# Cross-attention in a perceiver layer: weight rests moved on GpSimd and VectorE

## The chip, the cores and the metric

The kernel runs on the 8 cores of one Trainium2 chip. Each core computes 4 of the 32 sequences with a copy of all weights; the cores don't talk to each other. A core has five engines that run their own queues in order and wait for each other on semaphores: TensorE (PE; its weight loads stand as PEld), VectorE (DVE), ScalarE (ACT), GpSimd (POOL) and SyncE (SP), which issues DMAs. The metric is the device time of the slowest core in microseconds.

## The reference

One layer with three parts, each added to the stream x of 32 x 64 tokens of 256 columns. The change lies in the first, the cross-attention: 16 query heads in 4 groups that share a key and value head, and keys from 128 tokens of a context beside the 64 own ones.

```python
q = (x @ wq).reshape(B, L, NUM_HEADS, HEAD_DIM)
k = (x @ wk).reshape(B, L, NUM_KV_HEADS, HEAD_DIM)
v = (x @ wv).reshape(B, L, NUM_KV_HEADS, HEAD_DIM)
q = rms_norm(q, q_norm_w)
k = rms_norm(k, k_norm_w)
k_ctx = rms_norm((h_ctx_kv @ wk_ctx).reshape(...), k_norm_w)
q = q * cos + rotate_half(q) * sin
k = k * cos + rotate_half(k) * sin
scores = jnp.einsum('blhd,bmhd->bhlm', q, k_full) * scale + mask
probs = jax.nn.softmax(scores, axis=-1)
out = jnp.einsum('bhlm,bmhd->blhd', probs, v_full)
...
x = x + _L0_xattn_ref(_layernorm(x), ctx, ...)
x = x + _L0_attn_ref(_layernorm(x), ...)      # a selective scan
x = x + _L0_ffn_ref(_layernorm(x), ...)       # self-attention, then a mixture of experts
```

## The kernel before

**Stages.** A core's 256 tokens are two tiles of 128. The stages follow each other: cross-attention (to about 117 us), the scan (to about 140), self-attention, mixture of experts. The queue of each engine is the order in which the code is written; no scheduler moves anything.

**Weights.** Products with weights run on TensorE in three passes over a high and a low part of each operand. A weight piece (128x1024) is loaded into `w_raw` by SyncE (`load`, L106), ScalarE copies it rounded into `w_high` (`round`, L110), and then VectorE or GpSimd subtracts the two and writes `w_low` (`rest`, L115). A product waits for the rest of its piece (`ready`). `w_raw`, `w_high` and `w_low` have 12 slots each. Pieces 0 to 11 are the cross-attention's (`XA_PIECES`: per group g of heads a "q", a "kv" and an "o" piece; 4 is o of group 0, 5 q and 6 kv of group 2, 7 o of group 1), later ones are the self-attention's.

**The eight steps.** The cross-attention goes over 8 steps s, a group of heads and a tile each (`XA_ORDER`; group 0 and 1 on both tiles, then 2 and 3). Each engine has a `run(s)`. Work is shifted: in step s TensorE projects q, the context's k and v, and the own k and v of step s+2, transposes the normed q and k of step s+1 and computes its scores, and finishes step s.

- ScalarE: exponentials of both batches (L457), normalisation of batch 1's probabilities (L463), the early rounds (first list of `XA_SPLITS[s]`), the copy of the transposed probabilities of batch 0 (PT0, L482), squares of q and of the context's k with their roots, the copy of the context's v (VC, L437), of q transposed (QT, L449), the high half of the output (OT, L494), the own k's square, the late rounds (second list).
- VectorE: reciprocals (L586), rope products of q (L552 to L555), its rests, the copy PT1 (L619), the norm weight on the context's k (L567), the copy of k transposed (KT, `k_copy`, L582), the low half of OT (L629), rope products of k and copies of v, the maxima of the next scores (L591).
- GpSimd: the normalisation of batch 0's probabilities (L719), in steps 0 to 2 the issue of a table's DMA (L730), `norms(s+2)`: the rope sum of q (L704), its scaling (L699), the sum of k (L712) and its scaling (L699); then its rest.
- TensorE: q of step s+2, transposes of batch 0's probabilities (`p_turn`, L837), context of step s+2, transposes of batch 1's, q transposed, values of batch 0 (L847, L848), k transposed (L815, L817), values of batch 1, own k and v of step s+2, the next scores (L828, L829), the output projection into `xa_ACC`.

Steps 6 and 7 project nothing; step 6 also normalises the scan's first tokens (`si_xn`), step 4 ends with two diagonals for the scan on VectorE (`diag`, L601).

`XA_SPLITS` holds both the rounds of ScalarE and the rests: VectorE takes the first list of a step, GpSimd the second.

```python
XA_SPLITS = [([4], [5]), ([6, 7], [8]), ([9], [10]), ([11], [12]), ([13], [14]), ([15], [16]), ([17], [18]), ([], [])]
```

Of the kernel before, what the change touches and what calls it, by code (L numbers as in the profile page):

```python
# [80 lines left out]
class Weights:  # L81
# [35 lines left out]
    def ready(self, j):  # L117

        same = sum((m in POOL_RESTS) == (j in POOL_RESTS) for m in range(j + 1))
        return (self.ready_pool if j in POOL_RESTS else self.ready_dve), same  # L120

# [167 lines left out]
XA_LAST = {g: max(s for s, (group, _) in enumerate(XA_ORDER) if group == g) for g in range(NG)}  # L289
TILE0_LAST = max(s for s, (_, t) in enumerate(XA_ORDER) if t == 0)  # L290

XA_SPLITS = [([4], [5]), ([6, 7], [8]), ([9], [10]), ([11], [12]), ([13], [14]), ([15], [16]), ([17], [18]), ([], [])]
SA_SPLITS = {h: 19 + h for h in range(HEADS - 1)}
UNITS_AHEAD = max(SA_SPLITS.values()) + 1 - ME_FIRST
ME_SPLITS = list(range(ME_FIRST + UNITS_AHEAD, PIECES))
POOL_RESTS = {1} | {j for _, by_pool in XA_SPLITS for j in by_pool} | set(SA_SPLITS.values())


def cross_attention(nc, X, xd, d, w, tables, first):
# [6 lines left out]
    with ExitStack() as ctx:  # L306
# [95 lines left out]
        def _(act):  # L402
# [57 lines left out]
            def normalise(s, b):  # L460
                act.wait_ge(rinv_full[b], s + 1)
                for pair in range(2):
                    done = act.activation(PR[b][:, pair, :], PR[b][:, pair, :], ACT.Copy, scale=rinv[b][:, pair:pair + 1])  # L463
                done.then_inc(pr_full[b], 1)
# [5 lines left out]
            def run(s):  # L470
                exps(s, 0)
                exps(s, 1)
                normalise(s, 1)
                for j in XA_SPLITS[s][0]:
                    w.round(act, j)
# [22 lines left out]
                if s == TILE0_LAST + 1:  # L498
                    first.keep(act, scan_banks[0])
                for j in XA_SPLITS[s][1]:  # L500
                    w.round(act, j)
# [23 lines left out]
        def _(dve):  # L525
# [32 lines left out]
            def project_q(s):  # L558
                bank, n = j_use["q", s]
                dve.wait_ge(J_full[bank], n + 1)  # L560
                rope(s, J[bank][:, :], 0, REP, 0).then_inc(J_dve[bank], 1)
# [17 lines left out]
            def k_copy(s):  # L579
                bank, n = t_use["k", s]  # L580
                dve.wait_ge(T_full[bank], n + 1)
                dve.tensor_copy(KT[s % 2][:], T[bank][:, 0:2 * KEYS].rearrange("p (b n) -> p b n", b=2)).then_inc(T_read[bank], 1)  # L582

            def inverse(s, b):
                dve.wait_ge(exp_full[b], 2 * s + 2)
                dve.reciprocal(rinv[b][:], rsum[b][:]).then_inc(rinv_full[b], 1)  # L586
# [6 lines left out]
            def residual(t, steps):  # L593
                dve.wait_ge(wo_done, steps)
                return dve.tensor_tensor(X[:, t, :], ACC[:, t, :], X[:, t, :], ALU.add)
# [8 lines left out]
            def run(s):  # L604
                inverse(s, 0)
                inverse(s, 1)
                if s == TILE0_LAST + 1:
                    residual(0, s).then_inc(x_full, 1)
                    dve.wait_ge(x_full, 1)
                    first.moments(dve)  # L610
                if s + 2 < XA_STEPS:
                    project_q(s + 2)
                for j in XA_SPLITS[s][0]:
                    w.rest(dve, j)
                bank, n = t_use["p", s, 1]
                dve.wait_ge(T_full[bank], n + 1)
                if s:
                    dve.wait_ge(pv_done[1], s)
                dve.tensor_copy(PT[1][:], T[bank][:, :].rearrange("p (a n) -> p a n", a=2)).then_inc(T_read[bank], 1)  # L619
                if s + 2 < XA_STEPS:  # L620
                    project_context(s + 2)
                if s == TILE0_LAST + 1:
                    first.normalise(dve)
                if s == TILE0_LAST + 2:
                    first.split(dve, scan_banks[1])
                if s + 1 < XA_STEPS:
                    k_copy(s + 1)
                dve.wait_ge(ot_hi, s + 1)
                dve.tensor_tensor(OT[:, LO].rearrange("p h (b l) -> p b h l", b=2),  # L629
                                  PO[:, :, :].rearrange("p b (h l) -> p b h l", h=REP),  # L630
                                  OT[:, HI].rearrange("p h (b l) -> p b h l", b=2), ALU.subtract).then_inc(ot_full, 1)
                if s + 2 < XA_STEPS:
                    project_kv(s + 2)
                if s + 1 < XA_STEPS:
                    maxima(s + 1)
                if s == TILE0_LAST - 1:
                    skip_diagonals()
# [34 lines left out]
            for s in range(XA_STEPS):  # L672
                run(s)
# [5 lines left out]
        def _(pool):  # L679
# [46 lines left out]
            for s in range(XA_STEPS):  # L726
                normalise(s, 0)
                if s < len(CONVERTED_TABLES):
                    table, source = CONVERTED_TABLES[s]
                    pool.dma_start(tables[table][:], d[source]).then_inc(tables["converted_in"], 16)  # L730
                if s == TILE0_LAST + 1:
                    first.deviation(pool)
                if s + 2 < XA_STEPS:
                    norms(s + 2)
                for j in XA_SPLITS[s][1]:
                    w.rest(pool, j)

        @block.tensor
        def _(pe):
# [1013 lines left out]
```

## Time and profile before

| | us |
|---|---|
| median of 3 runs (301.78 to 302.11) | 301.88 |
| the profiled execution | 301.73 |
| its slowest core, core 2, first to last instruction | 299.7 |
| TensorE busy on that core | 261.1 (87%) |
| ScalarE busy | 187.8 (63%) |
| VectorE busy | 182.2 (61%) |
| GpSimd busy | 145.0 (48%) |

The spans of the eight cores go from 296.7 to 299.7 us. All rows below are of core 2; their times count from its first instruction. A row of a timeline reads: start, duration, engine, line, operation, output<-inputs, shape, count, and in brackets how long the engine had been idle before it and what released it.

### The profile page before, as it was taken

The numbers are of one execution on the slowest core, as the hardware profiler recorded it, in microseconds if no ns is written. First come the engines' busy times: TensorE is split into PE (matmuls) and PEld (weight loads), VectorE is DVE, ScalarE is ACT, GpSimd is POOL, SyncE is SP. The second block draws the span as 40 slices with busy tenths as digits, with TensorE's granted clock in tenths as the row PEclk, the third lists the DMA queues.
The fourth block names the chain that finished last, engine by engine and source line by source line (L and its number), as shares of the span: only waits on it lengthen the run. The fifth ranks groups of instructions, "written<-read, shape, count | busy, mean of one in ns | idle before, by whom it ended". The sixth has DMA issues, their size and how long they took to land. (4 is left out here: it accounts for less than half of the span.)

```text
span 299.7 us, 5536 instructions; the slowest of 8 cores (296.7 to 299.7 us)
## 1 busy us (share of the span) xinstructions
PE 261.1 (87%) x1902; PEld 234.3 (78%) x1902; DVE 182.2 (61%) x417; ACT 187.8 (63%) x595; POOL 145.0 (48%) x152
## 2 busy tenths in 40 slices
PE   5587988889879696888967999999998799999994
PEld 4476967879769585454547899999997689999993
DVE  3677876666697526688984444434443446776762
ACT  3467997787778475798912466555544476566631
POOL 3387595585674441134410376776556034344342
PEclk9869999999999799999999999999999999999999
DMA  5997962620272021100000203432334415563001
GB/s 143 318 328 259 153 173 72 191 76 0 70 209 73 0 71 37 36 2 0 0 0 3 70 2 79 120 81 93 105 107 137 129 54 163 167 190 116 2 1 35
DMA packets 9883, 28.96 MB, mean 97 GB/s; under 512 B 1184, under 2 KB 2592, under 8 KB 9632
## 3 DMA queue, kind: packets, MB, share of 16 engines
q1 hardware_dynamic: 9024, 26.16, 28.5%
q0 software_dynamic: 688, 2.39, 4.0%
q8 instruction: 15, 0.25, 0.3%
q14 instruction: 12, 0.10, 0.1%
q10 hardware_dynamic: 144, 0.07, 0.1%
HBM read 29.13 MB, written 0.26 MB: 98 GB/s over the span
## 5 line engine op out<-in xcount | busy, mean ns | idle before, releaser
L115 POOL TENSOR_TENSOR w_low<-w_raw,w_high 128x1024 fp32r<-128x1024 f32 (+1 forms) x23 | 51.4, 2234 | 14.7 <-ACT w_high L110 13.6
L110 ACT ACTIVATE w_high<-w_raw 128x1024 fp32r<-128x1024 f32 (+1 forms) x53 | 50.1, 947 | 5.4 <-DMA w_raw<-w_attn_dram 5.4
L1581 POOL TENSOR_TENSOR me_HH<-me_hw,me_HH 128x256 fp32r<-128x256 f32 x25 | 22.2, 888 | 38.1 <-ACT me_HH L1487 38.0
L115 DVE TENSOR_TENSOR w_low<-w_raw,w_high 128x768 fp32r<-128x768 f32 (+1 forms) x30 | 34.1, 1138 | 4.3 <-ACT w_high L110 4.2
L126 PE MATMUL sa_J<-sa_HT,w_high 128*128 128x256 f32 x128 | 24.7, 291 | 0.9 <-DVE sa_HT L1285 0.9
L1319 POOL TENSOR_TENSOR sa_PR<-sa_PR,sa_rinv 128x256 f32<-128x256 f32 x16 | 9.8, 613 | 30.2 <-DVE sa_rinv L1262 30.2
L1037 DVE TENSOR_TENSOR_SCAN ss_state<-ss_decay,ss_BX 128x512 f32<-128x512 f32 x16 | 19.4, 1215 | 5.0 <-ACT ss_decay L994 4.5
L126 PE MATMUL me_ACC<-w_high,me_HH 128*128 128x256 f32 x100 | 22.2, 285 | 0.2
L1487 ACT ACTIVATE me_HH<-me_hw 128x256 fp32r<-128x256 f32 x25 | 10.5, 418 | 18.1 <-DVE me_hw L1552 17.7
L126 PE MATMUL xa_J<-w_high,xa_XT 128*128 128x256 f32 (+1 forms) x60 | 19.6, 379 | 1.5 <-DVE xa_XT L544 0.9
L1063 POOL TENSOR_TENSOR ss_cs<-ss_cy 128x256 f32<-128x256 f32 x14 | 10.2, 725 | 21.9 <-DVE ss_cy L1024 21.8
L126 PEld LDWEIGHTS sa_J<-sa_HT,w_high 128*128 128x128 f32 x128 | 19.5, 189 | 1.1 <-DVE sa_HT L1285 1.1
L1209 ACT ACTIVATE sa_PR<-sa_S,sa_nmax 128x128 f32<-128x128 f32 x32 | 11.5, 363 | 14.1 <-DVE sa_nmax L1257 14.1
L994 ACT ACTIVATE ss_decay<-si_dt,A 128x126 f32<-128x126 f32 x64 | 19.3, 385 | 0.0
L126 PE MATMUL me_G<-me_HT,w_high 128*128 128x256 f32 x100 | 18.8, 281 | 0.4 <-ACT me_sg L1481 0.4
L126 PE MATMUL me_U<-me_HT,w_high 128*128 128x256 f32 x100 | 18.7, 279 | 0.0
L837 PE MATMUL xa_T<-ident,xa_PR 128*128 128x128 f32 x64 | 9.7, 279 | 9.7 <-POOL xa_PR L719 9.7
L1552 DVE TENSOR_TENSOR me_hw<-me_C,me_hu 128x256 f32<-128x256 f32 x22 | 9.3, 425 | 14.4 <-PE me_C L1610 14.3
L126 PE MATMUL sa_J<-sa_HT,w_low 128*128 128x256 f32 x64 | 17.9, 280 | 0.0
L126 PEld LDWEIGHTS me_ACC<-w_high,me_HH 128*128 128x128 f32 x100 | 16.9, 188 | 1.0 <-POOL me_HH L1581 0.5
L704 POOL TENSOR_TENSOR xa_t<-xa_t 128x512 f32<-128x512 f32 x8 | 16.2, 2019 | 3.1 <-DVE xa_t L555 3.0
L699 POOL TENSOR_TENSOR xa_qn<-xa_t,xa_rs 128x512 f32<-128x512 f32 (+1 forms) x16 | 15.2, 948 | 4.9 <-ACT xa_rs L429 3.3
(256 smaller groups left out, 852.4 us busy)
## 6 DMA issues: line engine op xcount, KB each, us to landing
w_raw<-w_attn_dram SPq DMA_DIRECT2D x28, 512.0 KB, 6.0
w_raw<-w_moe_dram SPq DMA_DIRECT2D x25, 384.0 KB, 3.8
sel_e<-sel_e_dram POOLq DMA_DIRECT2D x1, 1408.0 KB, 7.8
sel_bc<-sel_bc_dram POOLq DMA_DIRECT2D x1, 768.0 KB, 10.3
xa_ctx_raw<-ctxT_dram SPq DMA_DIRECT2D x2, 256.0 KB, 9.1
plain<-plain_dram SPq DMA_DIRECT2D x1, 324.0 KB, 17.1
X<-x_dram SPq DMA_DIRECT2D x2, 128.0 KB, 6.4
xa_tab<-rope_norm_dram SPq DMA_DIRECT2D x1, 256.0 KB, 7.8
```

The source lines that it names most:

```text
L110: act.activation(self.part(HI, j), self.raw(j), ACT.Copy).then_inc(self.rounded, 1)
L115: engine.tensor_tensor(self.part(LO, j), self.raw(j), self.part(HI, j), ALU.subtract).then_inc(self.ready(j)[0], 1)
L126: last = pe.matmul(out, lhs(a), rhs(b), start=start and (a, b) == THREE[0], stop=stop and (a, b) == THREE[-1], **kw)
L699: return pool.tensor_tensor(qn[s % 2][:, heads, :], t1[s % 2][:, heads, :], rs[s % 2][:, heads, None].broadcast_to([P, heads.stop - heads. ...
L704: pool.tensor_tensor(t1[s % 2][:, 0:4, :], t1[s % 2][:, 0:4, :], t2[s % 2][:, 0:4, :], ALU.add).then_inc(t_sum, 1)
L994: last = act.activation(decay[q % DECAY_RING][:, m, :, 1:], inputs[t].dt[:, half, :].rearrange("p (b l) -> p b l", l=LEN)[:, :, 1:], ACT.E ...
L1037: dve.tensor_tensor_scan(state[q % RING][:].rearrange("p m t -> p (m t)"), decay[q % DECAY_RING][:].rearrange("p m b l -> p (m b l)"), BX[ ...
L1063: pool.tensor_tensor(cs[q % RING][:], cy[q % RING][:, 0:2, :], cy[q % RING][:, 2:4, :], ALU.add).then_inc(cs_full, 1)
L1209: last = act.activation(PR[h % 2][:, t, :], S[h % 2][:, t * P:(t + 1) * P], ACT.Exp, bias=nmax[h % 2][:, t:t + 1], accum_out=rsum[h % 2][: ...
L1319: pool.tensor_tensor(PR[h % 2][:], PR[h % 2][:], rinv[h % 2][:, :, None].broadcast_to([P, NT, P]), ALU.mult).then_inc(pr_full, 1)
L1487: act.activation(HH[i % 2][:, HI], hw[i % 2][:], ACT.Copy).then_inc(hh_hi, 1)
L1581: pool.tensor_tensor(HH[i % 2][:, LO], hw[i % 2][:], HH[i % 2][:, HI], ALU.subtract).then_inc(hh_full, 1)
```

## The change

GpSimd's rests stand behind the normalisation of batch 0 (and in step 6 behind the scan's deviation) and ahead of `norms(s+2)`, no longer at the end of the step; the rest that a step ended with now stands in the next step. VectorE's rests stand behind `k_copy`, no longer behind the rope products of q. The lists of rests are now apart from those of rounds. Step 0's early rounds are 4 and 5 and its late one 6; step 1's early one is 7. In step 1 VectorE rests 7 alone; GpSimd rests 5 and 6, of which 6 was VectorE's.

```diff
-XA_SPLITS = [([4], [5]), ([6, 7], [8]), ([9], [10]), ([11], [12]), ([13], [14]), ([15], [16]), ([17], [18]), ([], [])]
+XA_SPLITS = [([4, 5], [6]), ([7], [8]), ([9], [10]), ([11], [12]), ([13], [14]), ([15], [16]), ([17], [18]), ([], [])]
...
-POOL_RESTS = {1} | {j for _, by_pool in XA_SPLITS for j in by_pool} | set(SA_SPLITS.values())
+XA_DVE_RESTS = [[4], [7], [9], [11], [13], [15], [17], []]
+XA_POOL_RESTS = [[], [5, 6], [8], [10], [12], [14], [16], [18]]
+POOL_RESTS = {1} | {j for rests in XA_POOL_RESTS for j in rests} | set(SA_SPLITS.values())
...
                     project_q(s + 2)
-                for j in XA_SPLITS[s][0]:
-                    w.rest(dve, j)
                 bank, n = t_use["p", s, 1]
...
                     k_copy(s + 1)
+                for j in XA_DVE_RESTS[s]:
+                    w.rest(dve, j)
                 dve.wait_ge(ot_hi, s + 1)
...
                     first.deviation(pool)
+                for j in XA_POOL_RESTS[s]:
+                    w.rest(pool, j)
                 if s + 2 < XA_STEPS:
                     norms(s + 2)
-                for j in XA_SPLITS[s][1]:
-                    w.rest(pool, j)
```

GpSimd from the end of step 0 into step 1, before (xa_PR are the probabilities, xa_t the rope's products, xa_qn the normed q and k):

```order
L712 TENSOR_TENSOR xa_t<-xa_t 128x128
L699 TENSOR_TENSOR xa_qn<-xa_t,xa_rs 128x384
L115 TENSOR_TENSOR w_low<-w_raw,w_high 128x1024
L719 TENSOR_TENSOR xa_PR<-xa_PR,xa_rinv 128x384
L730 DMA smask_r<-smask_dram 128x128
L704 TENSOR_TENSOR xa_t<-xa_t 128x512
```

and after the change:

```order
L714 TENSOR_TENSOR xa_t<-xa_t 128x128
L701 TENSOR_TENSOR xa_qn<-xa_t,xa_rs 128x384
L721 TENSOR_TENSOR xa_PR<-xa_PR,xa_rinv 128x384
L732 DMA smask_r<-smask_dram 128x128
L115 TENSOR_TENSOR w_low<-w_raw,w_high 128x1024 x2
L706 TENSOR_TENSOR xa_t<-xa_t 128x512
```

The rest of piece 5 has moved from ahead of step 1's normalisation to behind it, and piece 6's has come beside it, ahead of the rope sum. In the steps that follow the same stands with one rest.

VectorE in step 0, before:

```order
L555 TENSOR_TENSOR xa_t<-xa_J,xa_sinw 128x4x64
L115 TENSOR_TENSOR w_low<-w_raw,w_high 128x1024
L619 COPY xa_PT<-xa_T 128x512
L567 TENSOR_TENSOR xa_t<-xa_J,xa_tab 128x256
L582 COPY xa_KT<-xa_T 128x384
L629 TENSOR_TENSOR xa_OT<-xa_PO,xa_OT 128x2x4x64
```

and after the change:

```order
L557 TENSOR_TENSOR xa_t<-xa_J,xa_sinw 128x4x64
L619 COPY xa_PT<-xa_T 128x512
L569 TENSOR_TENSOR xa_t<-xa_J,xa_tab 128x256
L584 COPY xa_KT<-xa_T 128x384
L115 TENSOR_TENSOR w_low<-w_raw,w_high 128x1024
L631 TENSOR_TENSOR xa_OT<-xa_PO,xa_OT 128x2x4x64
```

The rest has moved past PT1, the context's k and the copy of k, and stands right ahead of OT's low half. Steps 1 to 6 read alike (step 1 had two rests there).

ScalarE in step 0, before:

```order
L457 ACTIVATE xa_PR1,xa_rsum1<-xa_S1,xa_nmax1 128x192 x2
L463 ACTIVATE xa_PR1<-xa_PR1,xa_rinv1 128x192 x2
L110 ACTIVATE w_high<-w_raw 128x1024
L482 ACTIVATE xa_PT0<-xa_T0 128x512
L413 ACTIVATE xa_sq,xa_ss0<-xa_J0 128x128 x4
```

and after the change:

```order
L459 ACTIVATE xa_PR1,xa_rsum1<-xa_S1,xa_nmax1 128x192 x2
L465 ACTIVATE xa_PR1<-xa_PR1,xa_rinv1 128x192 x2
L110 ACTIVATE w_high<-w_raw 128x1024 x2
L484 ACTIVATE xa_PT0<-xa_T0 128x512
L415 ACTIVATE xa_sq,xa_ss0<-xa_J0 128x128 x4
```

One round more stands ahead of PT0 in step 0; in step 1 it is one round less.

## Rows read from the trace of the kernel before

**Rows 1.** List of waits, 26 to 108 us: total us, times, longest us.

```profile
PE xa_T L837 <- POOL xa_PR L719: 9.3, 6, 2.6
```

**Rows 2.** Stretches: length, busy us per engine, granted clock, DMA share, GB/s.

```profile
core 2: us, PE busy (x) PEld busy (x) DVE busy (x) ACT busy (x) POOL busy (x), PEclk, DMA share, GB/s
27.39:37.42 10.03, 9.42 (x65) 8.70 (x66) 7.12 (x19) 9.16 (x35) 5.63 (x7) 1.00 0.75 140
37.42:49.69 12.27, 10.50 (x74) 9.36 (x73) 9.30 (x19) 10.12 (x36) 8.28 (x8) 1.00 0.47 130
49.69:61.22 11.53, 10.28 (x73) 9.42 (x73) 7.24 (x18) 9.28 (x34) 8.01 (x8) 1.00 0.49 148
84.31:96.33 12.02, 10.30 (x73) 9.43 (x73) 10.09 (x20) 9.18 (x35) 6.80 (x7) 1.00 0.46 131
96.33:107.74 11.41, 8.47 (x48) 7.42 (x48) 5.60 (x14) 6.48 (x17) 4.18 (x5) 0.85 0.05 20
```

**Rows 3.** Timeline of GpSimd in step 2 and the start of step 3.

```profile
56.22 1.04 POOL L699 TENSOR_TENSOR xa_qn<-xa_t,xa_rs 128x512 f32<-128x512 f32 x1 [0.43 <-ACT xa_rs L429]
...
61.57 2.40 POOL L115 TENSOR_TENSOR w_low<-w_raw,w_high 128x1024 fp32r<-128x1024 f32 x1
63.93 0.82 POOL L719 TENSOR_TENSOR xa_PR<-xa_PR,xa_rinv 128x384 f32<-128x384 f32 x1
```

**Rows 4.** Timeline of TensorE, transposes of the probabilities in steps 3 and 7.

```profile
64.81 0.66 PE L837 MATMUL xa_T<-ident,xa_PR 128*128 128x128 f32 x4 [1.26 <-POOL xa_PR L719]
...
111.02 1.10 PE L837 MATMUL xa_T<-ident,xa_PR 128*128 128x128 f32 x8 [0.43 <-POOL xa_PR L719]
```

**Rows 5.** Timeline of ScalarE in step 2, to the first exponential of step 3.

```profile
49.69 0.42 ACT L457 ACTIVATE xa_PR<-xa_S,xa_nmax 128x192 f32<-128x192 f32 x1 [0.31 <-DVE xa_nmax L591]
...
52.35 1.04 ACT L110 ACTIVATE w_high<-w_raw 128x1024 fp32r<-128x1024 f32 x1
53.95 0.60 ACT L482 ACTIVATE xa_PT<-xa_T 128x512 f32<-128x512 f32 x1 [0.56 <-PE xa_T L837]
...
56.55 0.38 ACT L437 ACTIVATE xa_VC<-xa_J 128x256 f32<-128x256 f32 x1
...
58.32 0.60 ACT L494 ACTIVATE xa_OT<-xa_PO 128x512 fp32r<-128x512 f32 x1 [0.90 <-PE xa_PO L848]
...
61.22 0.42 ACT L457 ACTIVATE xa_PR<-xa_S,xa_nmax 128x192 f32<-128x192 f32 x1 [0.31 <-DVE xa_nmax L591]
```

**Rows 6.** Timeline of VectorE in step 2, to the first reciprocal of step 3.

```profile
56.96 0.42 DVE L567 TENSOR_TENSOR xa_t<-xa_J,xa_tab 128x256 f32<-128x256 f32 x1 [0.45 <-ACT xa_VC L437]
...
58.95 0.69 DVE L629 TENSOR_TENSOR xa_OT<-xa_PO,xa_OT 128x512 fp32r<-128x512 f32 x1 [0.94 <-ACT xa_OT L494]
...
60.63 1.02 DVE L591 TENSOR_REDUCE xa_nmax<-xa_S 128x2 f32<-128x384 f32 x2
62.17 0.17 DVE L586 RECIPROCAL xa_rinv<-xa_rsum 128x2 f32<-128x2 f32 x1 [0.51 <-ACT xa_PR L457]
```

**Rows 7.** Timeline of ScalarE in step 0, the copy PT0.

```profile
30.98 0.58 ACT L482 ACTIVATE xa_PT<-xa_T 128x512 f32<-128x512 f32 x1
```

**Rows 8.** Timeline of VectorE in step 0.

```profile
31.11 1.23 DVE L115 TENSOR_TENSOR w_low<-w_raw,w_high 128x1024 fp32r<-128x1024 f32 x1
...
33.97 0.42 DVE L567 TENSOR_TENSOR xa_t<-xa_J,xa_tab 128x256 f32<-128x256 f32 x1 [1.03 <-ACT xa_VC L437]
34.31 0.55 DVE L582 COPY xa_KT<-xa_T 128x384 f32<-128x384 f32 x1
```

**Rows 9.** Timelines of VectorE and GpSimd where both work from SBUF.

```profile
22.98 1.36 DVE L539 TENSOR_SCALAR xa_xn<-X,xa_mv,xa_rstd 128x256 f32<-128x256 f32 x1
...
41.16 3.46 DVE L115 TENSOR_TENSOR w_low<-w_raw,w_high 128x1024 fp32r<-128x1024 f32 x2
...
40.89 0.60 POOL L730 DMA_DIRECT2D smask_r<-smask_dram  x1
41.51 2.02 POOL L704 TENSOR_TENSOR xa_t<-xa_t 128x512 f32<-128x512 f32 x1
```

**Rows 10.** Timeline of ScalarE in step 6, the copy PT0.

```profile
100.56 0.60 ACT L482 ACTIVATE xa_PT<-xa_T 128x512 f32<-128x512 f32 x1 [0.53 <-PE xa_T L837]
```

## The prediction

> **What bounds the kernel now.** I read the list of waits of the cross-attention first, then its eight steps one by one in a table of stretches, then the timelines of one ordinary step on the four engines. In the table each stretch but the last begins and ends where ScalarE starts a step's first exponential; I call that instant E. Steps 0, 1, 2, 5 and 6 last 10.03, 12.27, 11.53, 12.02 and 11.41 us [rows 2]; steps 3 and 4 lie between, from 61.22 to 84.31, 11.55 each. TensorE runs at its higher level in all of them but step 6 (granted 0.85). Yet TensorE waits in six steps, 9.3 us in all, longest 2.6, before the transposes of the probabilities (xa_T from xa_PR), and the releaser is GpSimd [rows 1].
>
> The ordinary step 2 shows why. VectorE has the reciprocal 0.95 us after E (62.17 against 61.22) [rows 5, 6]. GpSimd could normalise batch 0 some 0.05 us after that 0.17 us instruction, at E+1.17. But the weight rest that ends its step before started at 61.57 and takes 2.40 [rows 3], so the normalisation starts at 63.93 = E+2.71, and the transposes at 64.81, 1.26 us after TensorE ran dry [rows 4]. The present cycle is therefore GpSimd's: its last norm, the rest, the normalisation, the transposes, TensorE to the values, OT's two halves, the k and v part on VectorE, GpSimd again. Only step 0 has no rest ahead of it, and it is the shortest full one.
>
> **What the change does to that cycle.** The normalisation now comes ahead of the rest, so it starts at E+1.17 and the transposes (0.88 later, 63.93 to 64.81) at E+2.05 [rows 3, 4]. That takes GpSimd out of the cycle, and I ask what is late next. I walk one ordinary step with the gaps between starts, which already hold the slight overlap of neighbours:
>
> - ScalarE: its early round stands at E+2.66 (52.35 against 49.69) and the copy of PT0 can follow about 0.94 later, its 1.04 less the overlap. In step 2 that copy waited 0.56 for TensorE; now the transposes are done at about E+2.71 (0.66 long), so ScalarE's own queue decides: PT0 at E+3.60 [rows 4, 5].
> - From PT0 to the copy of VC 2.60 (53.95 to 56.55), all ScalarE work; then 0.41 to VectorE's product of the context's k (56.96) [rows 5, 6].
> - VectorE: from that product to the copy of k 0.34 (33.97 to 34.31), then 0.47 for that copy (0.55 less 0.08). Now follows the rest, 1.23 long, 1.15 to the next start [rows 8]. OT's low half starts at E+8.57.
> - OT's low half to the maxima 1.68 (58.95 to 60.63), the maxima to the next E 0.59 [rows 5, 6].
>
> The sum is 3.60 + 2.60 + 0.41 + 0.34 + 0.47 + 1.15 + 1.68 + 0.59 = **10.84 us**, against 11.53. Of the 1.26 us wait only 0.69 is gained, because the rest leaves a place on VectorE where it stood in front of a wait (PT1 waits for TensorE's transposes) and goes to one where little waits: OT's high half, which bounded the low half before, starts 4.37 after PT0's old place (53.95 to 58.32), now at about E+7.1, and ends 0.6 later [rows 5]. Without the rest the low half could start at E+7.74; with it E+8.57. So 0.83 us of the rest is bare in every step.
>
> Now the steps apart.
>
> - **Step 0** loses. It had no GpSimd rest ahead, so nothing is gained; ScalarE gets a second early round. PT0 stood at 30.98 straight behind the one round [rows 7] and goes 0.94 later; the rest, which stood ahead of PT1 at 31.11 [rows 8], goes behind the copy of k. The walk gives 10.84 + 0.94 = 11.78 against 10.03: **-1.75**.
> - **Step 1** has one rest on VectorE instead of two, one early round instead of two, and two rests on GpSimd instead of one at the end. GpSimd: normalisation at E+1.17, the DMA issue of the mask and, as now, 1.39 after the normalisation the next piece of work (0.62 of it from 40.89 to 41.51) [rows 9], then two rests at 2.36 each (61.57 to 63.93) [rows 3]. Its rope sum of 512 columns starts at E+7.28, VectorE's rest is due at E+7.42. The two cannot run at once: in step 1 now, VectorE's two rests, 1.23 each alone, took 3.46 while GpSimd's sum, begun 0.35 after them, took 2.02 [rows 8, 9]. The sum itself must have taken some 1.15 (first rest over at 42.38, sum over at 43.53). If GpSimd is first by these 0.14 us, VectorE's rest waits until E+8.43, 1.0 longer: 11.85 against 12.27, **+0.42**. If VectorE is first, 10.84: +1.43. I take the first, as the walk puts it, and keep the other as a rival.
> - **Steps 2 to 4**: 34.62 - 3 x 10.84 = **+2.10**. Here GpSimd's rest runs from E+2.0 to E+4.4, beside work of VectorE that reads PSUM; its scaling of q waits for ScalarE as before (56.22) and is over before VectorE's rest.
> - **Step 5**: VectorE's two diagonals at the end of step 4 stood behind GpSimd's rest; that rest is gone from there. 12.02 - 10.84 = **+1.18**.
> - **Step 6** has no projections; TensorE waits longest here. PT0 stood at 100.56 = E+4.23 [rows 10] and comes at E+3.60: 0.63 is sure. Against more stands the normalisation of the scan's first tokens (xn), a VectorE instruction that now meets GpSimd's rest. Such an instruction took 1.36 at 22.98, while GpSimd summed [rows 9]. TensorE needs xn ahead of the second half of the values. For more speaks the low clock: 0.85 over 11.41 us is 3.4 us at the lower level [rows 2]; if the shorter wait spares that or moves it under the wait for xn, up to 1.0 more is gained. Between 0.6 and 1.6 I take **+1.0**, nearer the sure end.
> - **Step 7**: the rest ahead of the last normalisation goes behind it, where nothing waits. TensorE's wait there, 0.43 [rows 4], is gone: **+0.43**.
>
> Sum: -1.75 + 0.42 + 2.10 + 1.18 + 1.0 + 0.43 = 3.38. The profiled execution took 301.73; less 3.38 is 298.35. The median is 301.88, 0.15 above that execution, so I forecast **298.4**. What comes later starts earlier by the same: the scan's start hangs on the cross-attention's end alone, and the DMA moves little in step 6 (0.05 busy) [rows 2], so no load is raced. Counts of rounds, rests and loads are unchanged; piece 6 costs 2.40 on GpSimd in place of 1.23 on VectorE [rows 3, 8], in time for step 2's projection of context, which comes behind the next normalisation.
>
> The Trainium skill (SBUF — State Buffer, Who interferes with whom) says that a VectorE instruction with two SBUF inputs contends with a GpSimd instruction that reads SBUF, that a tensor_scalar can too, and that the issue order decides who is held. By that rule step 1 takes 11.85, and the trace agrees with it (3.46 for two rests of 1.23). Were the engines free of each other, step 1 would take 10.84, xn would come early, and the sum would be about 5.
>
> **The rivals.**
>
> *VectorE's rest is first in step 1.* The margin is 0.14 us of a chain of ten terms. Then 1.0 more is gained: 297.4.
>
> *The rest is hidden and TensorE becomes the bound.* A step of 11.53 without its wait of 1.26 is 10.27. Steps 1 to 5 would gain 2.00 + 3.81 + 1.75, and with step 0's lost round and 1.4 in steps 6 and 7 the time is 294. Against it: the 0.83 us that are bare above. It needs OT's high half to be that much later.
>
> *Slower: VectorE's rest and GpSimd's scaling of q collide in every step.* The scaling starts 2.27 after PT0 (56.22 against 53.95) and takes 1.04 [rows 3, 5], so it ends at PT0+3.31; the rest is due at PT0+3.82. GpSimd's own queue is free for it at about E+5.5, 0.35 before it is due. If the scaling comes over 0.5 us later, each of steps 0 and 2 to 5 pays up to 1.04 on VectorE's path: 5 x 1.04 less the 3.38 makes 1.8 lost, 303.5. It turns from gain to loss at a wait of 0.68 per step. For it: the new queue has the rest ahead of the sum in every step. Against: the slack just worked out, which moves with PT0 and not with E.
>
> *It does not free the normalisation.* GpSimd's last norm of a step ends 2.62 after OT's low half starts (58.95 to 61.57) [rows 3, 6], at E+11.19, and the next normalisation is due at E+12.01. If these 0.82 us are eaten, GpSimd holds again and the time stays near 301.7.
>
> *The clock falls in one more stretch*, as TensorE waits in step 0 for PT0 and for the k copy: step 6's 3.4 us at the lower level cost at most half of that, so 300.0.
>
> **How the numbers follow.** Forecast 0.50 (297.8 to 299.0 by step 6), VectorE first 0.20, TensorE's bound 0.05, collision 0.12, not freed 0.06, clock 0.07. A measurement of this kernel can tell about 0.2% from no change, 0.6 us. Faster: 0.50 + 0.20 + 0.05 + 0.07 = 0.82, of which I move 0.01 to no change; same 0.06 + 0.01 + 0.01 = 0.08, since a collision may also end within 0.2%; slower 0.11. The range must reach past VectorE first and the clock: 296.8 to 300.6 leaves out TensorE's bound, the collision and the unmoved case.
>
> **What would show it.** TensorE's waits for GpSimd at the transposes shrink from 9.3 us to under 5, and the table of stretches reads 11.8, 11.9 (or 10.8), then 10.8 four times. VectorE's rest stands directly behind the copy of k, with no idle time ahead of OT's low half. PT0 stands behind the round without a wait. In step 1 GpSimd's second rest ends about 7.3 after E, and the rest on VectorE shows 2.2 us instead of 1.23. Wrong would be a step 0 that is not longer, ordinary steps at 10.3 or at 11.9, or a rest on VectorE of over 2 us in each step.

## The result and the profile after

The changed kernel takes 300.58 us (median of 7 runs) where the kernel before takes 302.11 in runs on the same chip. The ratio is 0.9938, with a 95% interval of 0.9914 to 0.9961: faster by 0.6%. The profiled execution took 300.06 us (before: 301.73). Two of the seven runs were disturbed (one die at a lower clock throughout) and are left out of the ratio.

Rows of the kernel after carry line numbers two higher than before from L289 on, apart from a few near L619. First the spans of two cores, then the list of waits of core 7, the slowest, in cross-attention (26 to 109 us; columns as in [rows 1]):

```profile
core 2: 294.8 us, clock 0.994
...
core 7: 297.9 us, clock 0.971
```

```profile
DVE xa_PT L619 <- PE xa_T L839: 8.9, 7, 1.5
...
PE xa_T L839 <- POOL xa_PR L721: 4.9, 6, 1.9
```

TensorE's wait for GpSimd at the transposes went from 9.3 us [rows 1] to 4.9. VectorE, whose rest used to stand there, now waits for TensorE's transposes ahead of PT1. The stretches of core 7 (columns as in [rows 2]): steps 0 to 3, step 6, a piece inside step 6, step 7 to the last copy of the output, and the scan's start.

```profile
26.84:38.60 11.76, 10.46 (x71) 9.56 (x72) 7.07 (x19) 10.13 (x37) 4.62 (x7) 1.00 0.78 190
38.60:50.40 11.80, 11.15 (x76) 10.02 (x75) 7.85 (x18) 9.19 (x35) 10.46 (x9) 1.00 0.36 109
50.40:61.21 10.81, 9.69 (x70) 8.91 (x69) 6.86 (x18) 9.18 (x35) 7.30 (x8) 1.00 0.39 136
61.21:72.02 10.81, 10.32 (x73) 9.46 (x72) 6.85 (x18) 9.18 (x34) 6.74 (x7) 1.00 0.17 52
93.64:105.39 11.75, 8.91 (x40) 7.43 (x39) 7.42 (x13) 6.36 (x16) 4.29 (x5) 0.71 0.00 0
97.50:103.50 6.00, 5.53 (x18) 4.70 (x19) 4.21 (x4) 0.92 (x2) 2.36 (x2) 0.50 0.00 0
105.39:111.70 6.31, 6.28 (x46) 5.40 (x44) 2.42 (x7) 4.65 (x17) 3.15 (x2) 1.00 0.28 87
111.70:127.00 15.30, 12.02 (x62) 7.81 (x63) 8.34 (x21) 10.19 (x36) 2.32 (x6) 0.89 0.10 35
```

Against [rows 2] step 0 lost 1.73 us, step 1 gained 0.47, steps 2 to 4 gained 34.62 - 32.43 = 2.19 and step 5, also 10.81, gained 1.21. Up to here the gain is 2.14. Then step 6 lost: 11.75 against 11.41, at a granted clock of 0.71 where before had 0.85. Inside it TensorE ran at half speed (granted 0.50, the 1.2 GHz level) for the whole of a 6 us piece. The scan's start, at 0.89, has another such piece. On core 2 the same step shows what one piece costs in place of two (first to last row of step 6, then the piece):

```profile
93.03:103.80 10.77, 7.95 (x42) 6.74 (x41) 7.44 (x14) 6.37 (x17) 4.29 (x5) 0.84 0.00 0
...
97.90:100.40 2.50, 2.50 (x9) 2.04 (x9) 1.50 (x1) 0.60 (x1) 1.35 (x1) 0.50 0.00 0
```

From the granted clock over 92 to 110 us (0.91 on seven cores, 0.81 on core 7), TensorE was low for 2 x 0.09 x 18 = 3.2 us on seven cores and 6.8 on core 7; by stretches of 1 us a piece lasts 3.4. From the first exponential to the last copy of the output, seven cores take 83.0 to 83.6 us, core 7 84.87; before, core 2 took 87.0. From that copy to the mixture of experts core 2 takes 119.0 before and after, core 7 now 120.25. So the slowest core gains 2.13 in the cross-attention and gives 1.25 back in the scan; the median of the eight spans fell from 298.9 to 296.2, by 2.7, while the longest fell from 299.7 to 297.9, by 1.8. Of these 1.8 only 0.9 are the change's: core 7's first exponential came 0.55 earlier than core 2's had (26.84 against 27.39), and its mixture of experts was 0.35 shorter, and nothing here ties either to the change.

One ordinary step in the timelines of core 7, for comparison with [rows 3 to 6]: ScalarE, VectorE, GpSimd and TensorE in step 3 (E = 61.21).

```profile
61.21 0.42 ACT L459 ACTIVATE xa_PR<-xa_S,xa_nmax 128x192 f32<-128x192 f32 x1 [1.09 <-DVE xa_nmax L593]
...
64.82 0.58 ACT L484 ACTIVATE xa_PT<-xa_T 128x512 f32<-128x512 f32 x1
...
67.82 0.42 DVE L569 TENSOR_TENSOR xa_t<-xa_J,xa_tab 128x256 f32<-128x256 f32 x1 [1.28 <-ACT xa_VC L439]
...
68.62 1.22 DVE L115 TENSOR_TENSOR w_low<-w_raw,w_high 128x1024 fp32r<-128x1024 f32 x1
69.76 0.69 DVE L631 TENSOR_TENSOR xa_OT<-xa_PO,xa_OT 128x512 fp32r<-128x512 f32 x1
...
62.40 0.83 POOL L721 TENSOR_TENSOR xa_PR<-xa_PR,xa_rinv 128x384 f32<-128x384 f32 x1 [0.80 <-DVE xa_rinv L588]
63.18 2.40 POOL L115 TENSOR_TENSOR w_low<-w_raw,w_high 128x1024 fp32r<-128x1024 f32 x1
...
63.28 0.66 PE L839 MATMUL xa_T<-ident,xa_PR 128*128 128x128 f32 x4 [0.49 <-POOL xa_PR L721]
```

The normalisation starts at E+1.19 and now waits for its reciprocal, not for the rest. The transposes start at E+2.07, PT0 at E+3.61 straight behind the round, the rest at E+7.41 and OT's low half at E+8.55 with no idle time ahead of it: the prediction's walk had 1.17, 2.05, 3.60, 7.42 and 8.57.

Step 1 on VectorE and GpSimd, and step 6 on TensorE, VectorE and GpSimd:

```profile
46.01 2.20 DVE L115 TENSOR_TENSOR w_low<-w_raw,w_high 128x1024 fp32r<-128x1024 f32 x1
...
41.18 4.71 POOL L115 TENSOR_TENSOR w_low<-w_raw,w_high 128x1024 fp32r<-128x1024 f32 x2
45.85 1.27 POOL L706 TENSOR_TENSOR xa_t<-xa_t 128x512 f32<-128x512 f32 x1
...
95.72 1.39 PE L839 MATMUL xa_T<-ident,xa_PR 128*128 128x128 f32 x8 [1.90 <-POOL xa_PR L721]
97.97 1.08 PE L810 MATMUL xa_T<-ident,xa_qn 128*128 128x128 f32 x4 [0.86 <-ACT xa_PT L484]
...
101.62 1.06 PE L849 MATMUL xa_PO<-xa_PT,xa_VC 128*128 128x256 f32 x2
...
97.75 2.27 DVE L196 TENSOR_SCALAR si_xn<-X,si_mv,si_rstd 128x256 f32<-128x256 f32 x1
...
97.52 2.34 POOL L115 TENSOR_TENSOR w_low<-w_raw,w_high 128x1024 fp32r<-128x1024 f32 x1
```

In step 1 GpSimd's sum started 0.16 us ahead of VectorE's rest, which shows 2.20 instead of 1.22. In step 6 TensorE waited 1.90, worked 1.39 and waited 0.86; behind that its transposes of q take 1.08, where four took 0.65 in the kernel before, most of that at the upper level, and the products that follow take 1.06 a pair instead of the 0.59 to 0.67 of step 7. The wait ahead of the transposes had been 2.60 before, the later one 0.34: the first got shorter, the second longer, and the clock fell all the same: on core 7 at 97.1, as the second wait began, on core 2 at 97.5, just behind it.

### The profile page after: what moved, and what is told of

Read it like the earlier page. It is cut to its first block and busy times, and to the rows that moved or that the text cites. A ratio compares the mean times of both kernels' runs of the same rounds, so it can differ in the third digit from the quotient of the medians.

```text
span 297.9 us, 5536 instructions; the slowest of 8 cores (294.8 to 297.9 us)
## 1 busy us (share of the span) xinstructions
PE 264.0 (89%) x1902; PEld 236.4 (79%) x1902; DVE 178.1 (60%) x416; ACT 187.5 (63%) x595; POOL 143.4 (48%) x153
## 5 line engine op out<-in xcount | busy, mean ns | idle before, releaser
L115 POOL TENSOR_TENSOR w_low<-w_raw,w_high 128x1024 fp32r<-128x1024 f32 (+1 forms) x24 | 53.7, 2240 | 7.0 <-ACT w_high L110 6.0
L115 DVE TENSOR_TENSOR w_low<-w_raw,w_high 128x768 fp32r<-128x768 f32 (+1 forms) x29 | 31.5, 1086 | 3.8 <-ACT w_high L110 3.8
L1082 PE MATMUL ss_BX<-ss_on_diagonal,ss_UT 128*128 128x512 f32 x32 | 17.4, 639 | 1.0 <-ACT ss_UT L272 1.0
L459 ACT ACTIVATE xa_PR<-xa_S,xa_nmax 128x192 f32<-128x192 f32 x32 | 13.0, 421 | 7.6 <-DVE xa_nmax L593 7.6
L701 POOL TENSOR_TENSOR xa_qn<-xa_t,xa_rs 128x512 f32<-128x512 f32 (+1 forms) x16 | 15.8, 984 | 4.2 <-ACT xa_rs L431 2.5
```

The lines of the kernel that those rows point to most:

```text
L115: engine.tensor_tensor(self.part(LO, j), self.raw(j), self.part(HI, j), ALU.subtract).then_inc(self.ready(j)[0], 1)
L459: act.activation(PR[b][:, pair, :], S[b][:, pair, :], ACT.Exp, bias=nmax[b][:, pair:pair + 1], accum_out=rsum[b][:, pair:pair + 1]).then_i ...
L701: return pool.tensor_tensor(qn[s % 2][:, heads, :], t1[s % 2][:, heads, :], rs[s % 2][:, heads, None].broadcast_to([P, heads.stop - heads. ...
L1082: pe.matmul(BX[q % BB_RING][:, :], UT[t][:, half, :], on_diagonal[t][:, states[0]:states[0] + WIDE, :], start=True, stop=True).then_inc(bx ...
```

## The experiments

Two questions: does the walk hold for the reason it gives, and is it the clock that took the rest of the gain? The theory: GpSimd leaves the cycle, VectorE's rest is bare behind k_copy, step 1 loses to a collision, and step 6 depends on TensorE's clock. The main rivals: one half of the change does all the good; step 1 is long for another reason; step 6 is long because the normalisation of the scan's tokens (xn) meets GpSimd's rest, whatever the clock. Step lengths below run from E to E, as before. The times have intervals of up to 0.4% to either side, so what a run says of one step is read from that step's length.

**GpSimd's rests alone** (the kernel before, VectorE's rests left in their old place, both of step 1's with them):

```diff
+XA_POOL_RESTS = [[], [5], [8], [10], [12], [14], [16], [18]]
...
+                for j in XA_POOL_RESTS[s]:
+                    w.rest(pool, j)
                 if s + 2 < XA_STEPS:
                     norms(s + 2)
-                for j in XA_SPLITS[s][1]:
-                    w.rest(pool, j)
```

> The kernel before with GpSimd's rests alone moved behind its normalisation (step 1: 5; step 2: 8; up to step 7: 18). Rounds and VectorE's rests as before. Theory (the cycle is ScalarE's and VectorE's once GpSimd is out of it, and VectorE's rest is bare only behind the copy of k): step 0 stays at 10.03; ordinary steps 2 to 5 come to some 10.35 us, as VectorE's rest meets GpSimd's rest there and holds PT1; step 1, with two rounds and two rests on VectorE against GpSimd's, is long, 12.3 to 13.2; steps 6 and 7 as in the changed kernel. In all about 5 us under the kernel before, 297. Rival (the gain comes from VectorE's rest being moved, GpSimd's place matters little): the steps stay at 11.5, the time within 1 us of before.

Measured: 302.2 us, ratio 1.001 (0.998 to 1.004), where 297 was expected. Steps 0 to 5 took 10.03, 14.9 to 16.1, 12.4, then 10.53 three times. VectorE's rests in steps 1 to 3 on core 2, GpSimd in step 1, and TensorE behind it:

```profile
40.81 5.55 DVE L115 TENSOR_TENSOR w_low<-w_raw,w_high 128x1024 fp32r<-128x1024 f32 x2
...
56.68 3.53 DVE L115 TENSOR_TENSOR w_low<-w_raw,w_high 128x1024 fp32r<-128x1024 f32 x1
...
69.02 1.72 DVE L115 TENSOR_TENSOR w_low<-w_raw,w_high 128x1024 fp32r<-128x1024 f32 x1
...
39.65 2.41 POOL L115 TENSOR_TENSOR w_low<-w_raw,w_high 128x1024 fp32r<-128x1024 f32 x1
42.00 1.28 POOL L705 TENSOR_TENSOR xa_t<-xa_t 128x512 f32<-128x512 f32 x1
...
47.10 0.66 PE L816 MATMUL xa_T<-ident,xa_qn 128*128 128x128 f32 x2 [3.26 <-DVE xa_PT L620]
```

In their old place VectorE's rests meet GpSimd's moved ones: two rests of 1.23 take 5.55, one takes 3.53 in step 2, where a DMA issue pushes GpSimd's rest 0.6 us back, and 1.72 in step 3. PT1 stands behind them, and TensorE waits 3.26 for it. In step 1 TensorE's clock fell as well, on all eight cores, on core 2 at 47.0 as that wait ended, so its length is not the collision's alone; step 2, at 1.00 throughout, has only the collision. What steps 3 to 5 gain, steps 1 and 2 lose. So this half alone gives nothing, but in steps 3 to 5 it is better than the whole change: 10.53 against 10.81.

**VectorE's rests alone** (the kernel before with its rests of the first list behind `k_copy`):

```diff
-                for j in XA_SPLITS[s][0]:
-                    w.rest(dve, j)
                 bank, n = t_use["p", s, 1]
...
                     k_copy(s + 1)
+                for j in XA_SPLITS[s][0]:
+                    w.rest(dve, j)
```

> The kernel before with VectorE's rests alone moved behind the copy of k (step 1 has two there). Rounds and GpSimd's rests as before. Theory: GpSimd's cycle stays, so steps 2 to 4 stay at 11.53 and step 5 at 12.0; step 0 grows by the bare part of the rest, 0.8 us, to 10.8, and step 1 by about 0.7. The time is 1 to 1.5 us over before, 303.3. Rival: VectorE's place is what gains; then the steps come under 11.2 us and the time under 300.

Measured: 307.69 us, ratio 1.018 (1.015 to 1.021), where 303.3 was expected. Steps 1, 2, 3 and 5 on core 1:

```profile
38.20:52.56 14.36, 12.38 (x75) 11.40 (x74) 8.00 (x19) 10.22 (x36) 7.27 (x8) 0.88 0.39 118
52.56:65.72 13.16, 10.73 (x65) 9.93 (x64) 6.86 (x18) 9.51 (x35) 7.26 (x8) 0.87 0.29 110
65.72:77.37 11.65, 10.31 (x73) 9.43 (x73) 7.06 (x18) 9.29 (x34) 6.74 (x7) 1.00 0.13 48
89.02:102.72 13.70, 11.87 (x74) 11.01 (x73) 9.25 (x20) 9.29 (x34) 6.79 (x7) 0.88 0.38 119
```

Where the clock held, a step is 0.1 longer than before (11.65 against 11.55): GpSimd still holds the cycle. In steps 1, 2 and 5 the clock fell, on two, seven and seven cores, and a fall cost 1.3 to 1.6 us (step 2 took 11.61 on the one core that kept the upper level); the expectation had no falls in it. Without them the second half loses too: steps 0 and 1 take 0.77 and 0.62 more where the clock held (10.80 and 12.89). It pays only in steps 1 and 2, where it takes VectorE's rests out of the way of GpSimd's.

**The rounds put back** (the kernel after with ScalarE's rounds of steps 0 and 1 as before):

```diff
-XA_SPLITS = [([4, 5], [6]), ([7], [8]), ([9], [10]), ([11], [12]), ([13], [14]), ([15], [16]), ([17], [18]), ([], [])]
+XA_SPLITS = [([4], [5]), ([6, 7], [8]), ([9], [10]), ([11], [12]), ([13], [14]), ([15], [16]), ([17], [18]), ([], [])]
```

> The changed kernel with ScalarE's rounds as before (step 0: 4 early, 5 late; step 1: 6 and 7 early, 8 late), rests as changed. Theory: step 0's length is the walk's 10.84 plus 0.94 per further early round, so step 0 falls from 11.76 to about 10.83; step 1 has one round more ahead of PT0, so VectorE's rest comes 0.94 later and meets GpSimd's sum no more: 11.8. The time is 0.9 us under the changed kernel. Rival (step 0 is lost to the rest alone): step 0 stays near 11.7.

Measured: 300.01 us, ratio 0.9905 (0.9869 to 0.9941). Step 0 took 10.80, 0.95 less than after: that is the second early round. Step 1 still took 11.81, now for another reason, as ScalarE and VectorE of core 2 show:

```profile
40.03 1.99 ACT L110 ACTIVATE w_high<-w_raw 128x1024 fp32r<-128x1024 f32 x2
41.93 0.57 ACT L484 ACTIVATE xa_PT<-xa_T 128x512 f32<-128x512 f32 x1
...
45.72 1.26 DVE L115 TENSOR_TENSOR w_low<-w_raw,w_high 128x1024 fp32r<-128x1024 f32 x1
```

Two rounds ahead of PT0 put the rest so late that GpSimd's sum (44.62 to 45.89) was all but over: 1.26 in place of 2.20. The collision is gone and the round costs as much.

**Piece 5's rest in step 0, piece 6's in step 1** (the kernel after):

```diff
-XA_POOL_RESTS = [[], [5, 6], [8], [10], [12], [14], [16], [18]]
+XA_POOL_RESTS = [[5], [6], [8], [10], [12], [14], [16], [18]]
```

> The kernel after, but GpSimd rests piece 5 in step 0 and piece 6 in step 1, each ahead of its rope sum, in place of both in step 1. Theory of the collision: in step 1 GpSimd's sum is over before VectorE's rest is due, so the rest takes 1.2 us and not 2.2, and step 1 takes 10.8 us, not 11.8; step 0 stays at 11.75, as the rest there runs before the rest on VectorE is due. Rival, that step 1 is long for another reason (the second rest itself, the DMA issue of the mask, or the second early round of step 0): step 1 stays at 11.8. Time: 1.0 less than after on a core with the same clock, ratio about 0.99.

Measured: 299.54 us, ratio 0.9915 (0.9883 to 0.9946). Steps 0 and 1 on core 2, and VectorE's rest in step 1:

```profile
27.64:39.39 11.75, 10.46 (x71) 9.56 (x72) 7.06 (x19) 10.12 (x37) 7.90 (x8) 1.00 0.70 171
39.39:50.20 10.81, 10.34 (x73) 9.45 (x72) 6.86 (x18) 9.19 (x34) 7.33 (x8) 1.00 0.42 132
```

```profile
46.80 1.22 DVE L115 TENSOR_TENSOR w_low<-w_raw,w_high 128x1024 fp32r<-128x1024 f32 x1
```

With one GpSimd rest in step 1, the rest on VectorE shows 1.22 and the step 10.80 to 10.83 on all cores: the 0.99 us that step 1 had above an ordinary step are the collision.

**TensorE kept busy in step 6.** `keep_warm` is a helper of the kernel that issues products of the identity with itself into a bank that is overwritten later. First 16 ahead of the transposes of batch 0 and 8 behind those of batch 1, in the kernel after; then 8 and 3, which is what the waits hold; then 10 and 1 in the kernel before:

```diff
+                if s == TILE0_LAST + 1:
+                    refill(pe, j_use["scan0"], J_act, J_dve)
+                    keep_warm(pe, scan_banks[0], ident, 8)
                 p_turn(s, 0)
...
                 p_turn(s, 1)
+                if s == TILE0_LAST + 1:
+                    keep_warm(pe, scan_banks[0], ident, 3)
```

> The changed kernel with 16 matmuls of 128 columns on TensorE ahead of step 6's first transposes and 8 behind its second, into a bank that the scan fills later. They only keep TensorE busy while it waits. Theory (the rest of the expected gain went to stretches at the lower clock in step 6 and at the scan's start, on the core that draws most of them): step 6 runs at the upper level on all cores and lasts 10.0 to 10.2 us on each, in place of 10.1 to 11.75; the time falls by 0.7 to 1.5 us against the changed kernel. Rival (step 6 is bound by the wait for xn behind GpSimd's rest, and the clock costs nothing): step 6 stays at 10.5 to 10.8 on most cores and the time within 0.3 us of the changed kernel.

> The changed kernel with 8 matmuls of 128 columns ahead of step 6's first transposes and 3 behind its second (the 24 of the run before took 3.7 and 1.9 us and held the transposes back by some 1.5). Theory (what is missing from the sum is TensorE's lower clock in step 6, and a step that meets none lasts 9.64 there, as on one core of an earlier run): step 6 lasts 9.6 to 9.9 us on every core, in place of 10.14 to 11.75, with no lower level in it; the time is 1.0 to 1.8 us under the changed kernel, 299. Rival (chance of the cores, not the clock): step 6 keeps its spread.

> The kernel before with 10 such matmuls ahead of step 6's first transposes and 1 behind its second. Theory: the lower level costs the kernel before 1.0 to 1.6 us in step 6 too, on nearly all cores; step 6 goes from 11.4 to about 10 us and the time falls by 1.0 to 1.6, to 300.6. Then the change's own gain, with the clock held up in both kernels, is e5 against this run: about 2.4 us. Rival (the kernel before loses nothing to the clock): it stays at 302.

Measured with 16 and 8: 299.52 us, ratio 0.9916 (0.9886 to 0.9945); no low piece in step 6 on any core, but the products took 3.73 and 1.95 us, longer than the waits, and the step came to 10.99. With 8 and 3: 298.9 us, ratio 0.9873 (0.9846 to 0.9899). Step 6 on core 7, and TensorE in it:

```profile
93.83:103.48 9.65, 8.92 (x64) 7.86 (x63) 7.34 (x14) 6.37 (x16) 4.29 (x5) 1.00 0.01 2
```

```profile
93.86 1.95 PE L134 MATMUL xa_J<-ident 128*128 128x128 f32 x16
95.91 1.39 PE L839 MATMUL xa_T<-ident,xa_PR 128*128 128x128 f32 x8
97.13 0.83 PE L134 MATMUL xa_J<-ident 128*128 128x128 f32 x6
98.16 0.63 PE L810 MATMUL xa_T<-ident,xa_qn 128*128 128x128 f32 x4 [0.19 <-ACT xa_PT L484]
```

The transposes of q start 4.33 us after E, as they did without the products on this core, and take 0.63 instead of 1.08. Step 6 is 9.65 on all eight cores, and the cross-attention 82.4 to 82.5. That it is the clock, and not something else that the products do, shows in the run with the rounds put back, which has none of them: on the two of its cores that kept the upper level step 6 takes the same (core 1):

```profile
92.69:102.32 9.63, 6.43 (x42) 5.35 (x41) 7.33 (x14) 6.35 (x16) 4.28 (x5) 1.00 0.00 0
```

In the kernel before, 10 and 1 give 301.36 us, ratio 0.9966 (0.9948 to 0.9985): step 6 is 9.74 or 9.75 on all cores, the cross-attention 85.32 to 85.37. Step 6 on core 2:

```profile
96.01:105.75 9.74, 9.24 (x70) 8.63 (x70) 5.60 (x14) 6.49 (x16) 4.20 (x5) 1.00 0.05 22
```

So with the clock held up in step 6 of both, the change itself is worth 85.35 - 82.48 = 2.87 us of cross-attention and 301.36 - 298.9 = 2.5 us of time, where the plain kernels differ by 1.5. In step 6 itself it is worth 0.09. With the products four cores of either kernel fell to the lower level at the scan's start, in the kernel before as well, which had none there without them; so its 1.7 us of step 6 became 1.0 us of time.

**Piece 16's rest out of step 6** (the kernel after; xn no longer meets it):

```diff
-XA_POOL_RESTS = [[], [5, 6], [8], [10], [12], [14], [16], [18]]
+XA_POOL_RESTS = [[], [5, 6], [8], [10], [12], [14], [], [16, 18]]
```

> The changed kernel with GpSimd's rest 16 moved from step 6 to step 7, so that xn meets no rest. Theory (in step 6 xn's wait, 2.27 in place of 0.40, is on the path only where the clock stays up): xn shows 0.4 us and step 6 falls by up to 0.9 us on cores at the upper level, by less on the others; the time is 0.2 to 0.8 us under the changed kernel. Rival (xn is the whole of what step 6 lacks): step 6 falls to about 9 us on all cores.

Measured: 300.36 us, ratio 0.9914 (0.988 to 0.9947). xn takes 0.40 instead of 2.27. On the two cores that kept the upper level step 6 took 9.08 and 9.09 (core 0, with its xn):

```profile
94.23:103.31 9.08, 6.26 (x42) 5.37 (x41) 5.57 (x14) 6.36 (x16) 1.96 (x4) 1.00 0.01 5
```

```profile
98.34 0.40 DVE L196 TENSOR_SCALAR si_xn<-X,si_mv,si_rstd 128x256 f32<-128x256 f32 x1
```

That is 0.57 below the 9.65 of the kernel after at the same clock: the price of xn's collision. On the others the clock fell and the step took 10.1 to 11.6. The clock is the larger of the two terms, and the smaller one does not bring it back.

**All of these together**: the rounds as before, piece 16's rest in step 7, 8 and 3 products in step 6; first with 9 more at the scan's start, then without them:

```diff
+                    keep_warm(pe, S[0].rearrange("p a n -> p (a n)"), ident, 3)
...
+            keep_warm(pe, M[1], ident, 4)
...
+            keep_warm(pe, M[1], ident, 2)
```

> The changed kernel with the rounds of the kernel before (0.95 us in step 0), the rest 16 in step 7, the sized matmuls in step 6, and further ones where TensorE waits around the scan's start (3 ahead of step 7's output projection, 4 ahead of the scan's first transposes, 2 behind its first C product). Theory (the parts add up): steps 10.8, 11.8, 10.8 four times, then 9.0 to 9.6; from the cross-attention's last output to the mixture of experts 119.0 on every core, none at 120.3 or more; the time is 296.0 to 297.0, ratio to before 0.981 to 0.984. Rival (the clock falls elsewhere instead): the ratio stays over 0.987.

> The combined kernel without the matmuls at the start of the scan: the rounds as before, piece 16's rest in step 7, the matmuls of step 6 (8 and 3). Cross-attention as in the combined run: steps 10.8, 11.8, four of 10.8, 9.1, in all 81.0 us. From the last copy of the output to the mixture of experts: 119.0 to 119.2 on cores that keep the upper level at the scan's start, 120.3 to 120.8 on the others. Where one core has the lower level there, the time is that of the combined run plus 0.2 or so, 297.2 to 297.9, ratio 0.982 to 0.985. If the scan's matmuls alone had held the combined run back, it is 296.5, ratio 0.981.

Measured: 297.64 us, ratio 0.9833 (0.9803 to 0.9863), where 296.0 to 297.0 was expected, and without the scan's products 297.68, ratio 0.9842 (0.9827 to 0.9857). Cross-attention took 81.0 to 81.1 us on every core of both. At the scan's start the products did not pay: on the cores that stayed at the upper level from the cross-attention on, the mixture of experts came 119.7 to 119.8 us behind the last copy, against 119.1 to 119.2 without them, and two cores fell to the lower level there all the same. Their own time stands in the chain (core 2):

```profile
111.30 1.13 PE L134 MATMUL ss_M<-ident 128*128 128x128 f32 x8 [1.35 <-PEq L308]
...
112.94 0.66 PE L134 MATMUL ss_M<-ident 128*128 128x128 f32 x4
```

**VectorE's rests of steps 3 to 5 back in their old place**, ahead of PT1, in the last of these kernels. The run of GpSimd's rests alone suggested it:

```diff
+XA_OLD_PLACE = (3, 4, 5)
...
+                for j in XA_DVE_RESTS[s] if s in XA_OLD_PLACE else []:
+                    w.rest(dve, j)
                 bank, n = t_use["p", s, 1]
...
-                for j in XA_DVE_RESTS[s]:
+                for j in XA_DVE_RESTS[s] if s not in XA_OLD_PLACE else []:
                     w.rest(dve, j)
```

> The kernel of e9, but VectorE's rest in steps 3, 4 and 5 stands where it did before, behind the rope products of q and ahead of PT1; in steps 0 to 2 and 6 it stays behind the copy of k. Theory, from the run with GpSimd's rests alone: behind k_copy the rest costs an ordinary step 10.81 - 10.54 = 0.27 us more than ahead of PT1, where it shows 1.7 us because GpSimd's rest holds it for half a microsecond; so steps 3, 4 and 5 take 10.5 each, the cross-attention 80.2 in place of 81.0, the time 296.9, ratio 0.981 to 0.983. Rival: the rest is held by all of GpSimd's rest and the sum, as in step 2 of that run (3.5 us), and the steps take 11.5 to 12.4, the time 300.

Measured: 296.7 us, ratio 0.9802 (0.9777 to 0.9827), the fastest of all. Steps 3 to 5 took 10.52 to 10.55 on every core, the cross-attention 80.1 to 80.2. VectorE's rest of step 4 on core 2 shows its hold-up:

```profile
75.11 1.72 DVE L115 TENSOR_TENSOR w_low<-w_raw,w_high 128x1024 fp32r<-128x1024 f32 x1
```

It takes 0.5 us longer than behind the copy of k, and the step is still 0.28 shorter, since there it fills a wait.

## Why the prediction was right, and where it was not

The direction was right, and the steps up to step 5 came as walked. The size was not: 298.4 was forecast and 300.58 measured, a gain of 1.5 in place of 3.5, and 300.58 lies only 0.02 below the upper end of the range. That the range held is luck: its end was set by the rival of the clock (300.0, chance 0.07), and core 7 had two further low pieces where that rival had one.

- **The cycle.** Right: GpSimd held it through the rest ahead of the normalisation. Out of that place the steps fell to 10.81, against a walk of 10.84. The run of VectorE's rests alone, with GpSimd's rest in its old place, stayed at 11.65.
- **"0.83 us of the rest is bare in every step."** Half right. The low half does follow the rest without a gap, and the walk's length stands. But as the price of the place it is too much: ahead of PT1 the same step takes 10.53, so the place costs 0.28 (rests of steps 3 to 5 moved back). There the rest meets GpSimd's and shows 1.72, and TensorE waits 0.24 for PT1 behind it; what a step takes with no rest on VectorE, no run shows.
- **Step 0**, -1.75: measured -1.73; 0.95 of it is the early round (rounds put back).
- **Step 1**, +0.42: measured +0.47 with the order that was taken, GpSimd's sum 0.16 us ahead (the walk had 0.14). The rival, VectorE first, gives 10.84 by the walk; with the collision taken away the step measured 10.81; that order itself was not run. The Trainium skill (SBUF — State Buffer, Who interferes with whom) lets the issue order decide who is held, and the rows agree: 2.20 behind the sum, 1.22 where the sum was over.
- **Steps 2 to 5**, +3.28: measured +3.40. The scaling of q never met the rest, so the rival of a collision in each step fell. In step 2 it fell by 0.04 us, which is luck: the DMA issue that the prediction counted in step 1 alone stands in step 2 too (0.60 at 52.36 on core 7) and pushed the scaling to 56.73, over at 57.77, with the rest at 57.81. In step 3 there were 0.5 us.
- **Step 6**, +1.0: this is the term that failed, -0.34 on the slowest core and +0.64 on core 2 (10.77). It had two parts. For xn the prediction used a neighbour's 1.36; it met a whole rest and took 2.27, which costs 0.57 in the step. That eats nearly all of the 0.63 that it called sure: with the clock held up in both kernels step 6 takes 9.74 before and 9.65 after, and with xn freed 9.08. For the clock it hoped to win part of the low piece back; the piece stayed on all eight cores, and on core 7 there were two. At the upper level the step would be 9.65, 1.76 less than before, but nearly all of that is the clock's and open to the kernel before too.
- **Step 7**, +0.43: measured +0.34 on core 7 (6.66 to 6.32), +0.62 on core 2 (6.04).
- **The rest of the time.** "What comes later starts earlier by the same" held on core 2 and failed on cores 7 and 1, where TensorE fell to the lower level again at the scan's start: 1.25 us on core 7, 1.7 on core 1. This is the rival of the clock, but not in its place: the extra pieces came in step 6 and the scan, not in step 0, which ran at 1.00 throughout.

The sum to the end of the cross-attention was 3.38; core 2 gained 87.0 - 83.6 = 3.4, and the slowest core 2.13. That core 2 meets the sum is luck: 0.36 too little in step 6 stands against 0.19 more in step 7, 0.12 in steps 2 to 5 and less than 0.1 in steps 0 and 1. The slowest core of this execution is the one with the most low pieces, and the time gained 1.5 to 1.9 us in place of 3.5.

What decides which core falls once more stays open: within one run cores with the same instructions differ. The phase in step 6 alone does not sort them, by stretches of 1 us: core 7's clock fell 3.4 us after E and stayed low for two pieces, core 4's fell at 3.1, core 0's at 3.7 and core 2's at 4.5, each for one. The two losses go together, though. In the four kernels after the change without products (the kernel after, rounds put back, piece 16's rest moved, pieces 5 and 6 apart) ten cores had two low pieces in step 6, and all ten had another within 15 us behind the last copy; of the other 22 cores one had (core 1 above). That is not the whole cause, as with products in step 6 two to four cores of each kernel fell there with no low piece before; the products put at the scan's start did not cure it.

## What to carry to other kernels

A walk from start to start over the engines that take turns gives the next cycle to a few hundredths of a microsecond, if each instruction of VectorE and GpSimd that can hold the other is checked for what runs beside it. Where two engines share filler work, choose its place step by step: here either half of the change alone gained nothing or lost, but in steps 3 to 5 GpSimd's half alone was best, and the best version has just that. Where TensorE waits two microseconds at a time, ask what the clock does on the worst core, and fill such a wait with products of just its length: in step 6 of the kernel before that gave back 1.7 us of the step (11.4 to 9.74) and 1.0 us of the time.

## What was not expected of the hardware

A whole instruction can be held, again and again: one rest of VectorE of 1.22 us alone took 3.53 while GpSimd ran a rest and a sum, and two took 5.55. An xn of 0.40 us took 2.27 behind a rest of 2.34 that had begun 0.23 earlier.

In the cross-attention the lower clock came in pieces of about 3.4 us, one or two at a time, behind waits of TensorE in every case followed above, and not on every core with the same waits: in the run without xn's collision two of eight cores kept the upper level through step 6 with no products added, in that with the rounds put back two, in that with pieces 5 and 6 apart one. A shorter wait did not prevent it (2.60 before, 1.90 after); products in the waits did, on all eight cores of the profiled execution of each of the six kernels that had them.
